# Narrow attention with score and maxima matmuls interleaved, values and sums regrouped, longer prologues, and a reordered router

### What is the reference?

```python
def _L0_xattn_ref(query, context, Wq, Wk, Wv, Wo):       # layer 2: the same without the four weights
    Q = (query @ Wq.T).reshape(B, T_q, 16, 8)
    K = (context @ Wk.T).reshape(B, T_c, 16, 8)
    V = (context @ Wv.T).reshape(B, T_c, 16, 8)
    scores = jnp.einsum('bqhd,bkhd->bhqk', Q, K) / jnp.sqrt(8)
    attn = jax.nn.softmax(scores, axis=-1)
    return jnp.einsum('bhqk,bkhd->bqhd', attn, V).reshape(B, T_q, 128) @ Wo.T

def _fused_branch(Q_side, K_side, V, W, U, b, router_w1, router_b1, router_w2, router_b2, expert_bias):
    xV = jnp.einsum('btd,kdr->btkr', Q_side, V)
    cum_yW = jnp.cumsum(jnp.einsum('btd,kdr->btkr', K_side, W), axis=1)
    h = jax.nn.gelu(Q_side @ router_w1.T + router_b1, approximate=False)
    weights = jax.nn.softmax(h @ router_w2.T + router_b2 + expert_bias, axis=-1)
    out = jnp.einsum('btkr,kdr->btd', xV * cum_yW * weights[..., None], U) + weights @ b
    ...
```

### What was edited?

The diff below is cut to what runs on the engines; `UNITS = (1, 0, 3, 2)` gives the new order of the score units.

- `maxima` takes functions to call behind each of its two matmuls; `slot` passes the score matmuls of one unit, in blocks of partitions other than those of the maxima.
- A slot now holds the values of both halves of its own step at its end, with the first maxima of the step after the next and the transposes of the maxima between them; the sums of step x-1 are transposed near the start of slot x, ScalarE copies them first in its slot, and VectorE normalises them behind the second reduction.
- The constants inside the slots are taken out; the opening of each attention has more.
- The last slot, the copy of the first output half (now on VectorE), the place of the context statistics behind the router's stack, and of the stack's transposes between the first two products, change as shown.

```diff
...
 
         STEPS = 2 * NG
 
+        UNITS = (1, 0, 3, 2)
+
         def a_rows(j):
             return slice(BLK * j, BLK * (j + 1))
 
...
                 nc.tensor.matmul(bank(a_bank(x, k)), a_selector(k, g, 1), half(lo, h), start=False, stop=True)\
                     .then_inc(A["yp"].sem, 1)
 
-            def maxima(x, n):
+            def maxima(x, n, beside=()):
+
+
                 pair, j = n // GH, n % GH
                 if n == 0:
                     at("y", 2 * x + 2)
...
                     last = nc.tensor.matmul(ps[:, 7 - n % 2, e * S:(e + 1) * S], a_y[a_rows(j), t * P:(t + 1) * P],
                                             half(a_ky, x % 4)[a_rows(j), pair * S:(pair + 1) * S],
                                             start=True, stop=True)
-                last.then_inc(A["mx"].sem, 1)
+                    if e:
+                        last.then_inc(A["mx"].sem, 1)
+                    for side in beside:
+                        side(e)
 
             def maxima_back(x):
                 at("m2", x + 1)
...
                                                a_m2[:, 4 * (x % 2) + t, :, :].rearrange("p j c -> p (j c)"), ident)
                 last.then_inc(A["mt"].sem, 1)
 
-            def scores(x, u):
+            def scores_ready(x, k):
+                at("p", 4 * x + k - 1)
+
+            def scores(x, k, *blocks):
+                u = UNITS[k]
                 b = u // 2
-                at("p", 4 * x + u - 1)
-                for kb in range(2):
+                for kb in blocks:
                     for j in range(2 * (u % 2), 2 * (u % 2) + 2):
                         last = nc.tensor.matmul(ps[:, j, kb * S:(kb + 1) * S],
                                                 half(a_ky, x % 4)[a_rows(j), b * S + kb * P:b * S + (kb + 1) * P],
                                                 half(a_yf, x % 2)[a_rows(j), b * S:(b + 1) * S],
                                                 start=True, stop=True)
-                last.then_inc(A["s"].sem, 1)
-
-            def values(x, b, *halves):
-
-                if b == 0 and 0 in halves:
+                if 1 in blocks:
+                    last.then_inc(A["s"].sem, 1)
+
+            def values(x, b):
+                if b == 0:
                     at("v", x + 1)
                     at("raw", x)
                 at("p", 4 * x + 2 * b + 2)
-                for kb in halves:
+                for kb in range(2):
                     for j in range(GH):
                         last = nc.tensor.matmul(ps[a_rows(j), 4, b * S:(b + 1) * S],
                                                 a_vg[:, 4 * (x % 2) + 2 * b + kb, j, :],
                                                 a_p[2 * b + j // 2][:, (2 * (j % 2) + kb) * S:(2 * (j % 2) + kb + 1) * S],
                                                 start=kb == 0, stop=kb == 1)
-                if 1 in halves:
-                    last.then_inc(A["pv"].sem, 1)
+                last.then_inc(A["pv"].sem, 1)
 
             def sums_back(x):
                 at("raw", x + 1)
-                if x + 3 < STEPS:
-                    at("y", 2 * (x + 3) + 2)
+                if x + 2 < STEPS:
+                    at("y", 2 * (x + 2) + 2)
                 else:
                     at("att", x)
                 for t in range(4 * (x % 2), 4 * (x % 2) + 4):
...
             def slot(x):
 
 
-                def more(n):
-                    maxima(x + 1, n)
+                def more(n, *units):
+                    for k in units:
+                        scores_ready(x, k)
+                    maxima(x + 1, n, [lambda e, k=k: scores(x, k, e) for k in units])
 
                 def next_rows(k):
                     if x + 2 < STEPS:
                         if k:
                             at("y", 2 * (x + 2) + 1)
                         else:
-                            at("att", x - 1)
+                            at("att", x)
                         rows(x + 2, k)
 
-                more(0)
-                if x:
-                    stream(2, 4, S)
-                else:
-                    stream(4, 3)
                 at("yf", x + 1)
-                more(1)
-                scores(x, 0)
-                more(2)
-                next_rows(0)
-                more(3)
-                if x == 0:
-                    stream(2, 3)
-                scores(x, 1)
-                more(4)
-                if x:
-                    values(x - 1, 1, 0)
-                more(5)
-                if x:
-                    values(x - 1, 1, 1)
-                more(6)
-                next_rows(1)
-                more(7)
-                scores(x, 2)
-                scores(x, 3)
-                values(x, 0, 0)
+                more(1, 0)
                 if x:
                     sums_back(x - 1)
+                more(2, 1)
+                more(3)
+                next_rows(0)
+                more(4)
+                more(5, 2)
+                next_rows(1)
+                more(6, 3)
+                more(7)
+                values(x, 0)
+                if x + 2 < STEPS:
+                    maxima(x + 2, 0)
                 maxima_back(x + 1)
-                values(x, 0, 1)
+                values(x, 1)
 
             def last_slot():
                 x = STEPS - 1
                 at("yf", x + 1)
-                scores(x, 0)
-                scores(x, 1)
-                values(x - 1, 1, 0, 1)
+                for k in range(2):
+                    scores_ready(x, k)
+                    scores(x, k, 0, 1)
+                sums_back(x - 1)
                 if c == 0:
                     quant_pe(pe, 7)
-                scores(x, 2)
-                scores(x, 3)
-                sums_back(x - 1)
-                values(x, 0, 0, 1)
+                for k in range(2, 4):
+                    scores_ready(x, k)
+                    scores(x, k, 0, 1)
                 if c == 0:
                     small_out_transposes(pe, 0)
-                values(x, 1, 0, 1)
+                values(x, 0)
                 if c == 0:
                     small_out_product(pe, 0)
+                values(x, 1)
                 sums_back(x)
                 if c == 0:
                     pe.wait_ge(s_qw, 1)
...
 
             def fill(n):
 
-                if c:
-                    stream(1, 5)
-                else:
+                if c == 0 and n < NT:
                     value_product(n)
+                stream(2 if c or n >= NT else 1, 0)
 
             pe.wait_ge(s_sel, 2 * c + 2)
             for k in range(2):
                 rows(0, k)
-                if c:
-                    stream(3, 6)
+                stream(3, 6)
             for n in range(8):
                 maxima(0, n)
                 if n < 2:
                     rows(1, n)
+                    if c:
+                        stream(1, 0)
                 else:
                     fill(n - 2)
-            fill(6)
-            fill(7)
+            for n in range(6, 10):
+                fill(n)
+            maxima(1, 0)
             maxima_back(0)
+            stream(6, 3)
             for x in range(STEPS - 1):
                 slot(x)
             last_slot()
...
                 at("pv", 2 * x + 2)
                 nc.scalar.activation(half(a_raw, x % 2), bank(4), ACT.Copy).then_inc(A["raw"].sem, 1)
 
-            def weights(x, u):
-                at("s", 4 * x + u + 1)
-                if x:
-                    at("pv", 2 * (x - 1) + u // 2 + 1)
+            def weights(x, k):
+                u = UNITS[k]
+                at("s", 4 * x + k + 1)
                 nc.scalar.activation(a_p[u], bank(2 * (u % 2), 2), ACT.Exp,
                                      scale=float(1.0 / np.sqrt(np.float32(DH8)))).then_inc(A["p"].sem, 1)
 
             def slot(x):
                 ahead = x + 2 < STEPS
+                if x:
+                    sums(x - 1)
                 weights(x, 0)
+                weights(x, 1)
                 if ahead:
                     stacked(x + 2, 0)
-                weights(x, 1)
+                weights(x, 2)
                 if ahead:
                     stacked(x + 2, 1)
-                if 0 < x < STEPS - 1:
-                    sums(x - 1)
-                weights(x, 2)
                 weights(x, 3)
                 if x and x + 1 < STEPS:
                     value_tiles(x + 1)
...
                 value_tiles(x)
             for x in range(STEPS):
                 slot(x)
-            if c == 0:
-                small_out_copy(act, 0)
-            else:
+            if c:
                 context_tiles_act(act, 0)
             sums(STEPS - 1)
             if c == 0:
-                small_out_copy(act, 1)
+                act.wait_ge(s_ot, 2)
+                small_out_copy(lambda dst, src: nc.scalar.activation(dst, src, ACT.Copy), 1)
             else:
                 context_tiles_act(act, 1)
 
...
             def slot(x):
                 for n in range(8):
```

(36 more changed lines are left out.)

### What does the profiler show before the change?

One profiled execution on the slowest core, in us unless ns is written; L12 is line 12 of the kernel. 1 busy time (PEld: TensorE's weight loads), 2 busy tenths in 40 slices (PEclk: granted clock), 3 DMA queues, 4 the chain that ended last, 5 costly groups with the idle time before them and its releaser, 6 DMA issues. The chain is left out here.

```text
span 898.7 us, 14203 instructions
## 1 busy us (share of the span) xinstructions
PE 827.2 (92%) x5190; PEld 582.0 (65%) x5190; DVE 636.7 (71%) x1169; ACT 450.5 (50%) x680; POOL 197.6 (22%) x163
## 2 busy tenths in 40 slices
PE   5999888979999989999899999699999789999997
PEld 3655565656676667777675556566766667777774
DVE  6557786667766777888754577767566768877875
ACT  3346542236655407999524456365554035555553
POOL 3000020023545420222400000144363211111112
PEclk9579989989999988999975698999999879999998
DMA  9100000130220100000440000002202000000000
GB/s 357 42 1 1 1 1 1 44 144 2 49 49 13 36 1 1 0 1 13 193 187 1 1 2 1 1 1 49 50 1 48 1 0 1 0 1 0 1 1 24
DMA packets 3662, 29.65 MB, mean 33 GB/s; under 512 B 561, under 2 KB 913, under 8 KB 2065
## 3 DMA queue, kind: packets, MB, share of 16 engines
q1 hardware_dynamic: 3600, 28.83, 9.3%
HBM read 28.20 MB, written 0.62 MB: 32 GB/s over the span
## 5 line engine op out<-in xcount | busy, mean ns | idle before, releaser
L187 PE MATMUL banks<-normed_t_high,work_split 128*128 128x512 f32 x250 | 111.7, 447 | 13.0 <-DVE work_split L1128 4.4
L713 DVE TENSOR_REDUCE work<-banks 128x2 f32<-128x512 f32 x128 | 85.8, 691 | 51.3 <-PE banks L450 51.0
L1071 POOL TENSOR_TENSOR work<-work 128x512 f32<-128x512 f32 x64 | 82.9, 1296 | 144.3 <-PE banks L931 108.3
L188 PE MATMUL banks<-normed_t_low,work_split 128*128 128x512 f32 x250 | 101.6, 406 | 0.0
L189 PE MATMUL banks<-normed_t_high,work_split 128*128 128x512 f32 x250 | 101.4, 405 | 0.0
L276 POOL TENSOR_TENSOR ln_rstd<-ln_var_eps,minus_half_and_newton 128x4 f32<-128x4 f32 x16 | 17.2, 1076 | 296.7 <-DVE ln_var_eps L242 287.9
L1799 ACT ACTIVATE work<-banks 128x512 f32<-128x512 f32 x68 | 40.7, 598 | 71.5 <-PE banks L189 71.5
L912 PE MATMUL banks<-work 128*64 128x256 f32 x512 | 70.1, 395 | 3.9 <-ACT work L1038 3.9
L1912 DVE TENSOR_TENSOR work<-work,banks 128x512 f32<-128x512 f32 x68 | 46.6, 687 | 36.0 <-ACT work L1799 35.5
L187 PE MATMUL banks<-work_split 128*128 128x512 f32 x148 | 64.2, 434 | 5.8 <-DVE work_split L1875 4.4
L187 PEld LDWEIGHTS banks<-normed_t_high,work_split 128*128 128x128 f32 x250 | 48.7, 195 | 31.8 <-issue 10.8
(11 more groups left out here) (288 smaller groups left out, 1797.1 us busy)
## 6 DMA issues: line engine op xcount, KB each, us to landing
raw_b<-in_wf SPq DMA_DIRECT2D x1, 6528.0 KB, 19.4
raw_a<-in_wf SPq DMA_DIRECT2D x1, 4096.0 KB, 13.4
raw_b<-reciprocal_rows SPq DMA_DIRECT2D x6, 512.0 KB, 5.9
raw_a<-reciprocal_rows SPq DMA_DIRECT2D x6, 512.0 KB, 5.9
raw_a<-in_wf SPq DMA_DIRECT2D x1, 2048.0 KB, 14.4
raw_b<-in_wb SPq DMA_DIRECT2D x1, 2048.0 KB, 19.6
raw_a<-in_wb SPq DMA_DIRECT2D x1, 2048.0 KB, 7.8
small_operands<-in_small SPq DMA_DIRECT2D x1, 1530.0 KB, 10.5
```

The source lines that it names most:

```text
L187: nc.tensor.matmul(o, w[0], m[0], start=start, stop=False)
L188: nc.tensor.matmul(o, w[0], m[1], start=False, stop=False)
L713: nc.vector.tensor_reduce(a_nm[:, t:t + 2, j], bank(7 - n % 2).rearrange("p (e k) -> p e k", e=2), AX.X, ALU.max, negate=True).then_inc(A[ ...
L1071: nc.gpsimd.tensor_tensor(w_ps[g % 2].rearrange("p (h q) -> p h q", h=2), v[:, :, 0, :], v[:, :, 1, :], ALU.add).then_inc(W["ps"].sem, 1)
```

### How long did it take before?

| what | value |
|---|---|
| time, median of 3 runs | 893.39 us (893.23 to 899.68) |
| profiled execution's own time | 900.51 us |
| its span | 898.7 us |
| TensorE busy (matmul) | 827.2 us, 92% |
| VectorE busy | 636.7 us, 71% |
| ScalarE busy | 450.5 us, 50% |
| GpSimd busy | 197.6 us, 22% |
| mean granted TensorE clock | 0.92 |

### What was expected?

The prediction took TensorE's instruction stream as the bound where the change acts. Steps -14, openings +4, clock -12.5, router -2 and last steps -1 gave about -26 us, from 893.4 to 867, with 849 to 886 holding it 8 times in 10.

### Faster or slower?

New time over old: 0.9688, so faster.

| | before | after |
|---|---|---|
| median | 893.31 us (891.25 to 899.68, 4 runs) | 865.82 us (860.59 to 870.53, 4 runs) |
| profiled execution | 900.51 us, span 898.7 | 863.55 us, span 861.7 |
| TensorE busy | 827.2 us | 784.8 us |
| VectorE / ScalarE busy | 636.7 / 450.5 us | 634.1 / 450.9 us |
| mean granted clock | 0.92 | 0.965 |

The ratio is 0.9688 (0.9618 to 0.9757).

What follows compares the result with a forecast made beforehand.

Steps and rivals of the forecast that it cites:

- TensorE's stream sets the pace; the values no longer wait for the copy of the sums; 1.0 us off a step: Narrow attention steps: TensorE's instruction stream sets the pace; 1.0 us off each of 14 steps, -14 us.
- The forecast of 8.6 us a step: A new attention step at full clock sums to about 8.6 us, where the old took 9.6.
- Scores beside maxima of other rows let fewer of them wait alone: Attention steps: score matmuls move beside other rows' maxima; a lone maxima pair holds TensorE 0.42 us until the next group.
- The constants of the openings bring back half of the 25 us of low clock: Five attention steps at 0.50 clock, 25.0 us in excess: constants right before the fall return half, -12.5 us.
- The openings cost 4 us: Openings of the attentions grow by constants and one maxima pair drawn forward: +4 us, an estimate.
- The last steps give 1 us: Last attention steps: sums transposed earlier and one copy on the idle vector engine, -1 us.
- The router gives 2 us: Router: the vector engine takes up the logits at once instead of after context statistics, -2 us.
- With both low stretches gone, near 853 us: Case where both stretches at 0.50 clock in the narrow attentions vanish: the kernel takes near 853 us.
- The strongest way to the other side: Nine full-clock steps also fall to 0.50, about 5 us more each, ending near 918 us; slower by over 1%: chance 0.08.
- The gain of 20 us: In the case of 918 us, the -20 us set against +45 us for nine steps falling to 0.50 clock.

### Why was the prediction right in its time and where its steps missed?

The forecast was 867 us, the measurement is 865.8 us. The main cause of the gain is the order of a narrow attention's step: with the new order and openings as short as before the kernel took 867.7 us. Within the order, most hangs on the place of the sums of the step before. With this one thing put back in the changed kernel it took 889.7 us, 1.1% under the kernel before in place of 3.1%; the changed kernel with only an output product moved, timed in the same rounds, took 866.5. That the sums alone, moved in the kernel before, would bring the gain was not tried.

The new order does two things. A step at full clock takes 8.41 us in place of 9.58. Of these 1.2 us the sums give 0.5 (8.9 with them late), since TensorE then finds the bank of the values free. The other 0.7 came with the values kept whole and the constants gone from the steps, where they had held TensorE 0.64 us each time (56.37 to 57.01 in the trace before); these were not tried apart. And the granted clock is at 1.00 (the 2.4 GHz level) in thirteen of fourteen steps, where before five ran at 0.50. In the two traces the fourteen steps go from 158.5 to 117.8 us, -40.8. At full clock they would have taken 131.7 before (twelve of 9.58, two of 8.35) and 116 after, an estimate from the steps that had it, so that about 15.6 us come from the shorter step and 25 from the clock. Some 7 of the 25 belong to the execution that was profiled: with only the router changed, the same fourteen steps took 151.2 us.

Point by point:

- *TensorE's stream sets the pace; the values no longer wait for the copy of the sums; 1.0 us off a step.* Right: 9.58 to 8.41, 15.6 us in place of 14. The wait of 0.64 us went, and came back with the sums put late. The forecast of 8.6 us a step held to 0.2, though the copy's wait makes only half of the difference and the prediction shows just two of the terms behind it.
- *Scores beside maxima of other rows let fewer of them wait alone.* Wrong as a cause. With a unit's scores behind the maxima instead of between them, the kernel took 864.7 us and the step 8.40. The eight matmuls take 0.58 us in either order. The trace before already showed maxima and scores of neighbouring groups starting together (both at 57.01). The Trainium skill, "TensorE: Matmul & The Clock Gate", section "Part 3: Packing small matmuls — row/col tiling", has it that a weight load overlaps with matmuls in flight only where the row group differs. The trace after agrees: the maxima's matmul starts at 56.36, the scores' weight load on other rows at 56.37, and the next load on the maxima's own rows at 56.47.
- *The constants of the openings bring back half of the 25 us of low clock.* This step failed twice. Nearly all came back in the profiled execution, and mostly not by the constants. Those alone, in the kernel before, took 8.4 us off the fourteen steps of the trace and put 3.9 on the openings, for 891.6 us (ratio 0.9965, 0.9924 to 1.0007), and the changed kernel without them took 867.7. With them the clock falls inside the first old step; without them it falls in the opening and is back within the first new one.
- *The openings cost 4 us.* They cost 4.0 and 2.7, so 6.7. The extra constants themselves are about 2.5 of it; the rest came with the maxima drawn forward and with TensorE's speed. In the first opening of this execution its 128x512 matmuls start 0.43 us apart until 16.5 us and 0.23 apart only then, in the trace before from 14.4 us on, though the profile's clock reads 1.00 in both. How the rest divides between the two was not measured.
- *The last steps give 1 us.* They cost 2.8, all of it in the first attention: 17.2 us from the last queries to the norm's second power, in place of 14.1. The clock falls there (mean 0.86, before 1.00; sixteen products with values at 95.89 take 1.94 us in place of 1.07), and the last sums stand behind two pieces of work of the first half. The last values come behind the output product, and the last normalisation behind the residual and norm on VectorE. With the product moved behind them the values came 1.6 us earlier and the end did not. How much of the 2.8 is the clock's was not settled, and that moving both pieces would help was not tried.
- *The router gives 2 us.* 3.1 in the two traces. The logits are taken up at once instead of 1.9 us late, and the context statistics run while TensorE and ScalarE handle the stack. Alone it made the block 1.5 us shorter and gave a ratio of 0.9945 (0.9904 to 0.9985), so that the forecast size fits and the 3.1 are in part the two executions.
- *With both low stretches gone, near 853 us.* They went, and the kernel took 865.8. The prediction's own terms give 893.4 - 13 - 25 = 855.4 for this case. The rest is that the 25 us were read from an execution 7.2 us above the median from which they were taken, and that openings and end cost 6.5 more.
- *The strongest way to the other side: without constants inside the steps the clock falls for good, 918 us.* It did not happen. The constants had covered a wait for the new queries, which the second half of the values now covers. The gain of 20 us set against the fall there follows from no terms of the sum, which give 13.

The time came out so near by luck: the misses offset each other. The clock returned 12 us more than forecast, the openings and the end cost 6.5 more, the router and the rest gave a few, and the pair of traces differs by 37.0 us where the medians differ by 27.5. The profiled execution of before had a mean clock of 0.92; nineteen others had 0.911 to 0.941, with 0.927 in the middle.

What stays open is how the order makes the clock fall. TensorE's busy share does not tell it: in the four steps before at full clock it was 35.83 of 38.4 us, in the changed kernel 30.14 of 33.64. The wait of 0.64 us does not by itself either: each of those four steps before had it and stayed at 1.00, and in the steps before that stayed at 0.50 it was 0.16 us or none. Only the consequence of the order is shown.

The Trainium skill, "TensorE: Matmul & The Clock Gate", section "A second HAM failure mode: psum-queue depth-cycling", tells of a kernel cycling through PSUM banks whose short idle times between groups of matmuls make the clock go to and fro. With the sums put late the clock did this: in the first attention it fell to 0.50 and rose again in three steps in a row, each time falling within 0.5 us of the values behind the wait (52.99, 63.40, 73.81). The next fall, at 84, came 1.7 us ahead of them, and the clock then stayed down to the attention's last queries. In the second attention the clock stood at 1.00 through three such waits (484.15, 493.00, 501.85) and fell at the fourth.

### What carries over to other kernels?

Where a pipeline's steps share one accumulation bank, let its reader go first in the next step: the wait is short in the trace, 0.64 us in a step here, but the place of that reader was worth 23 us over fourteen steps, most of it by the clock. Judge filler products against the order of the work behind them: alone in the old order they took 8.4 us off the steps of the trace and put 3.9 on the openings, and the time of the kernel did not change beyond its interval. Before taking a sum from one trace, see how far its execution lies from the median and how the same steps ran in another. Before interleaving matmuls of different rows by hand, see in the timeline whether neighbours start together already.

### What did the runs show of the hardware?

The granted clock can stay at 0.50 for 28.9 and 44.1 us while TensorE is busy 97% of the time (27.92 of 28.9, 42.96 of 44.1), and be at 1.00 in the same steps a moment later at 93%. Two orders of the same work, 8.41 and 8.9 us a step at full clock, differ by 23.9 us over the kernel: at most 7 by the longer step, the rest by the clock (mean 0.79 and 0.80 over the two attentions' steps in place of 0.96 and 1.00).
